# Causal masks of rotary attention as sixteen 32x32 tile products from a staircase table, with new orders of turns and new filler counts

### What does this kernel compute?

```python
def _L2_xattn_ref(q, k, v, Wq, bq, Wk, bk, Wv, bv, Wo, bo):
    NUM_HEADS = 16
...
    qh = _apply_rope(proj(q, Wq, bq))
    kh = _apply_rope(proj(k, Wk, bk))
    vh = proj(v, Wv, bv)
    scores = jnp.einsum('bhld,bhtd->bhlt', qh, kh) / jnp.sqrt(jnp.float32(hd))
    causal_mask = jnp.tril(jnp.ones((L, L), dtype=bool))
    scores = jnp.where(causal_mask, scores, -jnp.inf)
    probs = jax.nn.softmax(scores, axis=-1)
    attn = jnp.einsum('bhlt,bhtd->bhld', probs, vh)
    attn = attn.transpose(0, 2, 1, 3).reshape(B, L, D)
    return attn @ Wo.T + bo
...
x = x + tanh(g_xattn[0]) * L0_xattn(layernorm(x), ctx)   # 16 heads of 64, causal and key mask
x = x + tanh(g_ffn[0])   * L0_ffn(layernorm(x))          # three coupled "flow" cycles
x = x + tanh(g_xattn[1]) * L1_xattn(layernorm(x), ctx)   # attention inside blocks of 32
x = x + tanh(g_ffn[1])   * L1_ffn(layernorm(x))          # 16 experts, top 4
x = x + tanh(g_xattn[2]) * L2_xattn(layernorm(x), ctx)   # rotary, 16 heads of 8, causal
x = x + tanh(g_ffn[2])   * L2_ffn(layernorm(x))          # 8 experts, top-p
x = x + tanh(g_xattn[3]) * L3_xattn(layernorm(x), ctx)   # sigmoid attention
x = x + tanh(g_ffn[3])   * L3_ffn(layernorm(x))          # FP4 weights and inputs
```

### What does the change do?

A mask bank is no longer one product with a 128x128 identity. For each bank `qd` and each 32 output rows `i`, a 32x32 piece of the identity is multiplied with 32 rows of a table of 224 columns, whose repeated view of 128 columns starts at another column for each `i` (a causal mask is the same staircase, shifted). The row group of the array is (i + qd) % 4, so the sixteen products of the four banks take the sixteen different 32x32 tiles of the array. All sixteen are issued together; in the second pass they now come after the turning of the maxima, in one turn. The bf16 table `causal` is dropped, `step` and `step_T` are loaded later by a transfer of their own (224 + 224 columns of 128 rows, 112 KB), and the first transfer shrinks from 384 to 256 columns (96 to 64 KB). The orders of turns of all four engines are new (only TensorE's is shown below), and so are the filler counts: 130 products before, 122 after.

```diff
--- before.py
+++ after.py
@@ -50,28 +50,28 @@
 
 ORDER = {
     "tensor": (
-        "0101010000110110001011001001000110001101101000111010100110010101111100100011010010010101010110101101"
-        "01101001100110010010001001100000010101111101110110111010110011010101"
+        "0011001000110110001011010001000110001101101000111010101010010101111100100010101010011000110111011010"
+        "101001010011010010000010001101100110011110110110111010110011010110"
     ),
...
 }
 
 
 WARM = (
-    ("01200003", "010001211010111000", "00040", "6450040", "100241", "56000000000", "00000", "3121"),
-    ("10002010", "141000010011300104", "65330", "6000010", "050021", "20000000000", "04015", "0000"),
+    ("31010300", "001000022002000002", "00030", "6300320", "020302", "33000000000", "00000", "0312"),
+    ("10102200", "020001010001131321", "65310", "6000213", "320030", "01000000000", "30032", "0300"),
 )
 
 
@@ -116,7 +116,9 @@
 CONST_ITEMS = [("ident", P), ("in_quad", QUADS), ("head", QUADS), ("ones", P), ("twist", P), ("cos", P), ("sin", P),
                ("before4", 16), ("pair_rows", 4 * P)]
 CONSTS, CONST_COLS = column_plan(CONST_ITEMS)
-CONST16_ITEMS = [("ident", P), ("causal", P), ("causal_T", P)]
+STEP = 2 * P - 32
+CONST16_ITEMS = [("ident", P), ("causal_T", P), ("step", STEP), ("step_T", STEP)]
+FIRST_CONSTS16 = 2 * P
 CONSTS16, CONST16_COLS = column_plan(CONST16_ITEMS)
 
 
@@ -144,8 +146,10 @@
     c["ones"] = np.ones((P, P), f)
     c16 = {"ident": np.eye(P, dtype=f)}
     q, k = p[:, None], p[None, :]
-    c16["causal"] = np.where(k > q, NEVER, 0.0)
-    c16["causal_T"] = c16["causal"].T
+    c16["causal_T"] = np.where(k > q, NEVER, 0.0).T
+    apart = np.arange(STEP)[None, :] - (P - 32) - np.arange(P)[:, None] % 32
+    c16["step"] = np.where(apart > 0, NEVER, 0.0)
+    c16["step_T"] = np.where(apart < 0, NEVER, 0.0)
 
     pair = np.zeros((P, 4, P), f)
     for e in range(EXPERTS1):
@@ -329,7 +333,7 @@
             G.b = [Bank(G.psum[:, k, :], sem, 4 * g + k) for k in range(4)]
         vstep, astep, pstep = Signal(sem("vector_step")), Signal(sem("scalar_step")), Signal(sem("gpsimd_step"))
         loads = {n: sem(n) for n in [w[0] for w in WEIGHT_LOADS] +
-                 ["setup_loaded", "first_consts_loaded", "consts_loaded", "vectors_loaded", "key_mask_loaded", "energy_mask_loaded", "rows_loaded"]}
+                 ["setup_loaded", "steps_loaded", "first_consts_loaded", "consts_loaded", "vectors_loaded", "key_mask_loaded", "energy_mask_loaded", "rows_loaded"]}
         cleared = sem("tables_cleared_by_gpsimd")
         tuples_ready = sem("epsilon_tuples_by_vector")
         gates_ready = sem("tanh_gates_by_scalar")
@@ -544,6 +548,16 @@
 
                     for qd in quads:
                         mm(G.psum[:, qd, :], ident16, mask.unsqueeze(1).broadcast_to(quad_wide), start=True, stop=False)
+                def tiled_masks(G, step):
+
+                    seen.wait_ge(loads["steps_loaded"], 16)
+                    for qd in range(QUADS):
+                        for i in range(4):
+                            own, turn = slice(32 * i, 32 * i + 32), (i + qd) % 4
+                            rows = slice(32 * turn, 32 * turn + 32)
+                            at = P - 32 - 32 * i
+                            mm(G.psum[own, qd, :], ident16[rows, rows], step[rows, at:at + P].unsqueeze(1).broadcast_to([32, 4, P]),
+                               start=True, stop=False, tile_position=(32 * turn, 32 * i))
                 def big_scores(G, p):
 
                     fill(G, G.b[2 * p])
@@ -624,20 +638,14 @@
                     G.o_ready = [bank.last]
                 def turned_scores(G):
 
-                    whole = C16("causal_T")
-                    fill(G, G.b[0])
-                    masks(G, (0,), whole)
-                    claim(G.b[1])
-                    masks(G, (1,), whole)
-                    yield
-                    claim(G.b[2])
                     bank = G.b[3]
                     claim(bank)
                     pe.transpose(bank.t[:, 0:P], flat(G.nmax8[:, :, :]), ident).then_inc(*bank.hand("scalar"))
-                    masks(G, (2,), whole)
-                    yield
-                    claim(bank)
-                    masks(G, (3,), whole)
+                    yield
+                    fill(G, G.b[0])
+                    for bank in G.b[1:4]:
+                        claim(bank)
+                    tiled_masks(G, C16("step_T"))
                     seen.wait_ge(*G.q_spread.next())
                     for qd in range(QUADS):
                         quad_product(G, qd, G.k8, G.blocks8, False, False)
@@ -787,7 +795,7 @@
                     fill(G, G.b[0])
                     for bank in G.b[1:4]:
                         claim(bank)
-                    masks(G, range(QUADS), C16("causal"))
+                    tiled_masks(G, C16("step"))
                     seen.wait_ge(*G.k_spread.next())
                     seen.wait_ge(*G.q_turned.next())
                     for qd in range(QUADS):
@@ -1616,7 +1624,7 @@
                 sp.dma_start(groups[0].x0[:, 0, :], x[0]).then_inc(groups[0].x_in, 16)
                 load_weights(sp, "k0b_loaded")
                 sp.dma_start(groups[1].x0[:, 0, :], x[1]).then_inc(groups[1].x_in, 16)
-                sp.dma_start(cst16[:, :], consts16).then_inc(loads["first_consts_loaded"], 16)
+                sp.dma_start(cst16[:, 0:FIRST_CONSTS16], consts16[:, 0:FIRST_CONSTS16]).then_inc(loads["first_consts_loaded"], 16)
                 sp.dma_start(cst[:, 0:FIRST_CONSTS], consts[:, 0:FIRST_CONSTS]).then_inc(loads["first_consts_loaded"], 16)
                 sp.dma_start(key8[:, :], keymask).then_inc(loads["key_mask_loaded"], 16)
                 load_ctx(1)
@@ -1630,6 +1638,7 @@
                 sp.dma_start(cst[:, FIRST_CONSTS:], consts[:, FIRST_CONSTS:]).then_inc(loads["consts_loaded"], 16)
                 sp.dma_start(e_mask[:, :], energy_mask).then_inc(loads["energy_mask_loaded"], 16)
                 load_weights(sp, "layer1_loaded")
+                sp.dma_start(cst16[:, FIRST_CONSTS16:], consts16[:, FIRST_CONSTS16:]).then_inc(loads["steps_loaded"], 16)
                 sp.dma_start(sw[:, :], setup_w).then_inc(loads["setup_loaded"], 16)
                 for name in ("w1_2_loaded", "w2_2_loaded"):
                     load_weights(sp, name)
```

More of the change, by code:

```diff
@@ L52 @@
     "tensor": (
-        "0101010000110110001011001001000110001101101000111010100110010101111100100011010010010101010110101101"
-        "01101001100110010010001001100000010101111101110110111010110011010101"
+        "0011001000110110001011010001000110001101101000111010101010010101111100100010101010011000110111011010"
+        "101001010011010010000010001101100110011110110110111010110011010110"
     ),
     "vector": (
[L57 to L60, removed]
+        "1100000011110000001000100001f111111111100000ff1111000100f0011111ff00010000ff1f0f011011ff100100110001"
+        "01f0111010000f0ff0f0010f000f10f10101f0110f11111101100111101f10000001f100111ff111f1111f1100000ff00111"
+        "101000010001001100011110100010101111010001010000110011111011111111f000000001000101010001010101101101"
+        "111111111000000010110110110110101101001110011"
     ),
     "gpsimd": (
-        "01010101f01fffffffffff0fff10100f11"
+        "100101010ffff1ffffffff0fff101011f0"
     ),
     "scalar": (
-        "0000001101011100f11010011100100000011001101101100110101010111011100000001111011011010011010001011000"
-        "10100010110110f101110011010101"
+        "00111000000101011100101f1100001000011001101101100110101010111011100000001111010111100011010000110100"
+        "01001010110110101f110011010110"
     ),
```

### What did one profiled run look like?

The page is one execution under the profiler, slowest core; times in us unless marked ns, Lnnn a source line. Parts: engine busy times, 40 slices in busy tenths (PEclk is TensorE's granted clock), DMA queues, the critical chain, the costliest instruction groups (busy, mean ns, idle before and its releaser), DMA issues.

```text
span 187.9 us, 4148 instructions; the slowest of 8 cores (183.3 to 187.9 us)
## 1 busy us (share of the span) xinstructions
PE 158.4 (84%) x1678; PEld 122.2 (65%) x1679; DVE 118.4 (63%) x380; ACT 75.9 (40%) x213; POOL 28.2 (15%) x45
## 2 busy tenths in 40 slices
PE   7889998989999986989999899999999997725013
PEld 2774766867768674769767556879999995401002
DVE  0242889814334786875888995475455564599992
ACT  3123899573634521535302603352333324703031
POOL 4110000101001011012104896610000101110000
PEclk9999999999969999996999999999999999985555
DMA  4989999900000000000000000000000000000000
GB/s 95 207 244 360 326 326 331 341 39 0 3 0 0 3 0 3 3 0 5 0 3 0 0 3 0 3 0 2 3 0 2 3 0 0 3 0 0 0 0 28
DMA packets 3332, 11.00 MB, mean 59 GB/s; under 512 B 753, under 2 KB 1905, under 8 KB 2930
## 3 DMA queue, kind: packets, MB, share of 16 engines
q1 hardware_dynamic: 3314, 10.74, 18.5%
HBM read 10.61 MB, written 0.13 MB: 57 GB/s over the span
## 4 chain that ended last, share of the span: by engine, by line
PE 59%; DVE 25%; DMA 5%; ACT 4%; issue 3%; SPq 2%; POOL 1%; DVEq 0%
PE banks L950 8%; PE banks L961 7%; PE banks L459 5%; PE banks L473 5%; DMA weights_sb<-in_weights 5%; PE banks L914 2%; PE banks L541 2%; PE banks L681 2%; ACT PT L1524 2%; PE banks L503 2%; DVE P L1069 2%; PE banks L535 2%; POOL rstd L1396 1%; PE banks L885 1%; PE banks L508 1%
## 5 line engine op out<-in xcount | busy, mean ns | idle before, releaser
L1396 POOL TENSOR_TENSOR rstd<-mean_var,minus_half 128x1 f32<-128x1 f32 x16 | 8.8, 552 | 129.7 <-DVE mean_var L1003 129.7
L459 PE MATMUL banks<-consts_sb 128*128 128x256 bf16 x130 | 23.5, 279 | 1.1 <-ACT PT L1524 0.7
L1583 ACT ACTIVATE PT<-banks,vectors_sb 128x128 f32<-128x128 f32 x32 | 9.8, 364 | 18.0 <-PE banks L961 18.0
L961 PE MATMUL banks<-xnT,weights_sb 128*128 128x128 f32 x128 | 16.7, 276 | 0.0
L950 PE MATMUL banks<-weights_sb,PT 128*128 128x128 f32 x128 | 16.6, 276 | 0.0
L1270 DVE TENSOR_SCALAR PT<-banks,vectors_sb 128x128 f32<-128x128 f32 x32 | 9.7, 346 | 10.1 <-PE banks L961 10.1
L459 PEld LDWEIGHTS banks<-consts_sb 128*128 128x128 bf16 x130 | 12.3, 102 | 5.5 <-issue 2.5
L950 PEld LDWEIGHTS banks<-weights_sb,PT 128*128 128x128 f32 x128 | 15.3, 192 | 0.2
L961 PEld LDWEIGHTS banks<-xnT,weights_sb 128*128 128x128 f32 x128 | 15.4, 192 | 0.0
L1473 ACT ACTIVATE P<-banks,minus_maxima 128x128 f32<-128x128 f32 x32 | 11.4, 397 | 1.7 <-DVE minus_maxima L1051 1.7
L1445 ACT ACTIVATE PT<-banks,vectors_sb 128x128 f32<-128x128 f32 (+2 forms) x18 | 6.4, 361 | 8.5 <-PE banks L473 6.3
(11 more groups left out here) (295 smaller groups left out, 375.5 us busy)
## 6 DMA issues: line engine op xcount, KB each, us to landing
weights_sb<-in_weights SPq DMA_DIRECT2D x1, 2372.0 KB, 22.1
weights_sb<-in_weights SPq DMA_DIRECT2D x1, 2304.0 KB, 27.5
weights_sb<-in_weights SPq DMA_DIRECT2D x1, 1546.0 KB, 13.4
weights_sb<-in_weights SPq DMA_DIRECT2D x4, 256.0 KB, 4.8
weights_sb<-in_weights SPq DMA_DIRECT2D x2, 512.0 KB, 9.0
setup_weights<-in_setup_w SPq DMA_DIRECT2D x1, 960.0 KB, 15.5
consts_sb<-in_consts SPq DMA_DIRECT2D x1, 520.0 KB, 10.6
weights_sb<-in_weights SPq DMA_DIRECT2D x1, 161.0 KB, 9.4
```

The costliest lines, as they stand in the source:

```text
L459: mm(bank.t[:, 0:WARM_COLS], ident16, cst16[:, 0:WARM_COLS], start=True, stop=True)
L961: last = mm(bank.t[:, half * P:(half + 1) * P], W("w1_2")[:, at:at + P], G.xnT[:, 0, :], start=True, stop=True)
L1396: pool.tensor_tensor(G.rstd[:, :], G.mean_var[:, :, 1], minus_half[:, :], ALU.pow).then_inc(*G.from_pool.up())
L1583: ins = act.activation(G.PT[:, (e % 2) * 8 + c, :], bank.t[:, (c - 2) * P:(c - 1) * P], ACT.Relu, bias=V("b1_2")[:, at:at + 1])
```

### How long did it take before?

| | before |
|---|---|
| time, median of 3 runs (lowest to highest), us | 189.84 (189.83 to 191.88) |
| time of the profiled execution, us | 190.04 |
| its span on the slowest core, us (all cores: 183.3 to 187.9) | 187.9 |
| granted TensorE clock, mean of the cores' dies | 0.949 and 0.947 (slowest core 0.927) |
| busy: PE, PEld, DVE, ACT, POOL, us | 158.4, 122.2, 118.4, 75.9, 28.2 |
| chain that ended last: PE, DVE, DMA, ACT, issue | 59%, 25%, 5%, 4%, 3% |

### Faster or slower?

Run time went up by 1.7%.

| | before | after |
|---|---|---|
| time, us, median of the executions of this comparison (lowest to highest) | 191.40 (189.83 to 192.00, 5) | 193.39 (of the four kept: 193.09 to 193.70) |
| ratio of the kept executions, 95% interval | 1 | 1.0169 (1.0118 to 1.0220) |
| span of the profiled execution, slowest core, us (all cores) | 187.9 (183.3 to 187.9) | 191.2 (185.9 to 191.2) |
| busy in it: PE, DVE, us | 158.4, 118.4 | 157.6, 119.6 |

The change made the kernel 1.2 to 2.2% slower.

The account below looks back on a forecast made before the run. TensorE was taken as nearly gapless where the change acts, the chain running partly over VectorE (102.9 to 111.9 us). Gains of 0.8 (masks), 0.2 (filler) and 0.1 (orders) gave 189.84 - 1.1, about 188.7 us; 8 in 10 between 187.0 and 190.4.

Parts of the forecast that it names:

- The length of a set of masks: On TensorE, sixteen 32x32 tile products should take 0.4 to 0.5 us a set instead of 0.97.
- What of it lies on the path: Of about 2 us of TensorE's time saved by shorter masks, 0.8 us was counted as gain, VectorE's queue hiding part.
- The new orders of turns: The new orders of turns were put at a gain of 0.1 us.
- the strongest counter-case: VectorE stands in a late wait in neighbouring layers and thinner filler lowers the clock: 191.1 us; no separate chance given.
- The clock: In the strongest counter-case, thinner filler drops TensorE's granted clock once more for 4.7 us, half lost; no separate chance given.
- The filler term: Eight fewer filler products on TensorE, 1.2 us in all, mostly in idle time: 0.2 us gained.
- The weaker rival: Tile products sharing a bank or array rows run four at a time, no faster than before: 189.8 us; no chance given.

### Why was the prediction wrong?

I forecast 188.7 us, 0.6% faster than the 189.84 of the table; the kernel takes 193.3 to 193.4 us, 1.7% more than before. The cause in short: the new orders of turns, with the filler counts that belong to them, make the kernel 2.0% slower even with no tile mask in it. The masks themselves got shorter as forecast. A fall is here a stretch of 3.4 us or more in which the granted clock of TensorE is at half, ahead of the tail. Point by point:

- **The length of a set of masks** (0.4 to 0.5 us from other tile products of 24 to 29 ns each, instead of 0.97) was right: 0.37 on the chain, 0.44 in the timeline.
- **What of it lies on the path** (0.8 us, with the masks that now stand behind the turned maxima counted in) was sized too high. In the old orders tile masks brought a core without a fall from 125.6 to 125.2 us between its third and its last normalization, 0.4 us. The shorter masks alone are worth 1.0 (whole masks at the very same places needed 126.2), but the move costs 0.6, because two of the masks of the second pass stood inside a wait for the maxima before.
- **The new orders of turns, put at a gain of 0.1 us**, are the step that failed first, and they are the main cause of the slowdown. With whole masks in the new orders and filler counts, and no tile mask at all, the kernel was 2.0% slower than before (1.3 to 2.7%); a core without a fall needed 128.5 us between those two normalizations instead of 125.6, and seven of eight cores had a fall, before two. Tile masks win back 1.5 of these 2.9 us, which leaves the 127.0 us of the full change, 1.4 above before. Against tile masks in the old orders the new ones cost 1.7 us, and 1.5 of them lie in one stretch: from the 11th to the 12th of the 16 normalizations, while one group's rotary attention ends, 8.65 us instead of 7.18. With new orders only from rotary attention on it is 8.65 too, with new ones only up to the experts 7.18. I took a list that the diff itself calls new as neutral, and no row was behind that 0.1. That the strictly ordered VectorE would stand longer in waits I named only as the strongest counter-case.
- **The clock**, which I named only in that same counter-case and gave few chances, is the second cause. Among the kept executions 26 of 32 cores had a mean granted clock below 0.94, before 65 of 216, and a fall of 3.4 us costs a core 1.4 to 1.6 us. I priced one (4.7 us long, half of it lost) too high, and laid it to the thinner filler. That was wrong: with the old filler counts put back in the new orders the kernel took 196.5 us. Two things bring falls. The new orders do, with whole masks too. And tile masks do, near 110 us: with tile masks in the old orders four cores of eight fell there, with filler added in the idle stretch still four, at 192.6 us (ratio 1.016, 1.008 to 1.023), and with whole masks at the very same places none, at 190.5 us (ratio 0.997, 0.993 to 1.001). In the profile of the full change two cores fell there, at 115 us, and four between 46 and 69.
- **The filler term** (8 products fewer, mostly in idle time, 0.2 us) could not be measured apart from the orders that it belongs to; it was no independent term. With the old counts put back all eight cores of the profile had a fall, so the fastest core's 187.4 us instead of 185.9 is the clock's cost and not that of the products.
- **The weaker rival**, tiles that run four at a time, did not happen: sixteen took 0.37 us where four whole masks took 0.97.

So each half of the change, taken alone, already makes the kernel about as slow as both do: new orders with whole masks 2.0%, tile masks in the old orders (with filler added) 1.6%, both 1.7%. Of the 2.7 us that the slowest core lost (188.5 to 191.2 us, means), the fastest core lost 2.0 as well (183.9 to 185.9): 1.4 of these between the third and the last normalization, the rest ahead of the third or behind the last, and not isolated.

What stays open: which turns make the stretch from the 11th to the 12th normalization 1.5 us longer. Two candidates that could be read in the trace, two normalizations held by GpSimd and twelve transposes ahead of a projection, were put back one at a time: the first left 8.47 us there and the whole distance at 127.0, the second 8.65 and no gain in cores with a single fall. A third is seen and was not put back: between the statistics of a normalization and their last step VectorE now has two evictions of the other group, and from the residual to the normalization it is 2.03 us (119.07 to 121.10) instead of the 1.65 with tile masks in the old orders (117.58 to 119.23). What brings the falls between 46 and 79 us, which whole masks in the new orders have too, was not isolated, and neither was what it is in the tile masks that brings those near 110.

### What carries over to other kernels?

Price a new order of turns as a change of its own, from the rows, and never as neutral: here it cost more than the shortened work gave. Where every engine works in a fixed order, a turn moved on one engine only pays if the other engines' orders let its successor run. And compare the distances between the same milestones in both kernels: here one stretch of 8 us held most of the loss.

Before whole-array products are cut into small tiles in a stretch where TensorE has waits, look at the granted clock of every core of several executions, not at the busy share of one: here the shorter masks (0.37 us a set instead of 0.97) came with more falls, at about 1.5 us each, on the core that sets the end.

### What did the runs show of the hardware?

- Sixteen 32x32 products of 512 bf16 columns, each on its own tile and over four banks, pass in 0.37 us, 23 ns apart.
- A core whose TensorE was busy 2.50 us of 3.40 with tile masks lost its clock, one that was busy 2.40 of 3.40 with whole masks kept it. With tile masks 24 of 64 profiled cores had a fall that starts between 105 and 118 us, with whole masks 0 of 24.
- Some falls lasted 10.2 us with TensorE busy all through (10.20 of 10.20 us); 104 of the 118 products of one such stretch took 4 or 32 rows, or 32 columns, of the array.
- A VectorE operation of 0.35 us took 1.28 us when a GpSimd tensor product of 1.26 us had started 0.07 us ahead of it, and 1.35 us when one of 1.27 us started with it.
